# One opening block, half of its maxima moved into the first attention, key items packed in row halves, slots rearranged

**Trace summary.** The page is one execution under the profiler, slowest core; times in us unless marked ns, Lnnn a source line. Parts: engine busy times, 40 slices in busy tenths (PEclk is TensorE's granted clock), DMA queues, the critical chain, the costliest instruction groups (busy, mean ns, idle before and its releaser), DMA issues.

```text
span 3223.8 us, 51509 instructions
## 1 busy us (share of the span) xinstructions
PE 2966.1 (92%) x16524; PEld 1296.1 (40%) x16524; DVE 1886.4 (59%) x4658; ACT 1807.2 (56%) x2146; POOL 1311.2 (41%) x1356
## 2 busy tenths in 40 slices
PE   3489999999999999989999999999999999999999
PEld 1234444434443344443444444444444434443433
DVE  3546556665566565564665655666556666566453
ACT  0044667446664566546575465744666446665576
POOL 1131364413652245513555136441364314652254
PEclk8689999999999999999999999999999999999999
DMA  3120444204431134303343033420444104431243
GB/s 97 40 57 1 112 105 105 57 16 120 116 93 37 45 105 127 82 22 83 96 118 83 1 100 102 115 63 2 115 111 103 51 22 115 127 86 31 57 121 92
DMA packets 175717, 252.40 MB, mean 78 GB/s; under 512 B 50662, under 2 KB 82294, under 8 KB 175358
## 3 DMA queue, kind: packets, MB, share of 16 engines
q1 hardware_dynamic: 175456, 249.12, 30.4%
HBM read 159.00 MB, written 12.63 MB: 53 GB/s over the span
## 4 chain that ended last, share of the span: by engine, by line
PE 81%; DVE 6%; issue 2%; ACT 1%; SPq 1%; DMA 1%; POOL 1%; POOLq 0%; ACTq 0%
PE ps L1201 16%; PE ps L1164 16%; PE ps L1219 15%; PE ps L1185 8%; PE ps L516 7%; PE ps L538 3%; PE ps L589 2%; PE ps L600 2%; PE ps L540 2%; PE ps L619 2%; PE ps L530 2%; SPq L845 1%; DMA wide<-front 1%; DVE front L645 1%; PE ps L563 1%
## 5 line engine op out<-in xcount | busy, mean ns | idle before, releaser
L1283 ACT ACTIVATE rest<-ps 128x1024 f32<-128x1024 f32 x1024 | 992.5, 1022 | 385.9 <-PE ps L1201 384.3
L1265 ACT ACTIVATE rest<-ps 128x1024 f32<-128x1024 f32 (+3 forms) x768 | 608.1, 810 | 664.9 <-PE ps L1164 652.3
L1370 POOL TENSOR_TENSOR rest<-rest 128x512 f32<-128x512 f32 x480 | 629.6, 1312 | 765.0 <-DVE rest L1319 759.9
L1201 PE MATMUL ps<-wide,w1s 98*128 98x512 f32 x2048 | 624.8, 425 | 31.0 <-ACT rest L1283 31.0
L642 DVE CUSTOM_DVE_ANT_0 rest<-ps,maskd 128x128 f32<-128x128 f32 (+3 forms) x1024 | 462.1, 488 | 300.9 <-PE ps L516 294.3
L1360 POOL TENSOR_SCALAR_AFFINE_SELECT rest<-rest 128x256 f32<-128x256 f32 x512 | 210.7, 419 | 930.6 <-ACT rest L1265 905.0
L1319 DVE SCALAR_TENSOR_TENSOR rest<-ps,b2c,wide 128x512 f32<-128x512 f32 x512 | 383.1, 748 | 301.8 <-PE ps L1219 276.9
L1219 PE MATMUL ps<-rest,w2s 128*32 128x512 f32 x4096 | 551.5, 611 | 0.6 <-ACT rest L1283 0.6
L1201 PEld LDWEIGHTS ps<-wide,w1s 98*128 98x128 f32 x2048 | 339.2, 188 | 520.0 <-ACT rest L1283 336.5
L1164 PE MATMUL ps<-wide 49*128 49x512 f32 (+3 forms) x2304 | 491.1, 519 | 15.2 <-DMA wide<-front 14.1
L645 DVE TENSOR_REDUCE front<-ps 128x1 f32<-128x512 f32 x512 | 329.6, 685 | 140.7 <-PE ps L516 134.8
(11 more groups left out here) (134 smaller groups left out, 2369.6 us busy)
## 6 DMA issues: line engine op xcount, KB each, us to landing
wide<-gate_rows SPq DMA_DIRECT2D x1024, 128.0 KB, 2.8
wide<-front SPq DMA_DIRECT2D x480, 64.0 KB, 2.0
wide<-front SPq DMA_DIRECT2D x192, 128.0 KB, 2.3
ao<-in_x SPq DMA_DIRECT2D x16, 512.0 KB, 4.8
heads<-front SPq DMA_DIRECT2D x64, 128.0 KB, 2.4
xs<-in_x SPq DMA_DIRECT2D x16, 512.0 KB, 5.1
out<-xs SPq DMA_DIRECT2D x16, 512.0 KB, 3.5
wide<-ao SPq DMA_DIRECT2D x96, 64.0 KB, 2.3
```

The source lines that it names most:

```text
L1201: mm = pe.matmul(bank(2 * (u % 2) + k), L.w1s[:, e, :], L.x2[:, c, 4 * j + 2 * p + k, :], start=True, stop=True)
L1265: nc.scalar.activation(L.pt[:, u % PTS, :, f:HALF], L.ps[:, 2 * (u % 2):2 * (u % 2) + 2, 0:HALF - f], ACT.Exp, scale=SCALE).then_inc(S["c_ ...
L1283: nc.scalar.activation(L.hm[:, u % HM, :], bank(2 * (u % 2), 2), ACT.Gelu).then_inc(S["e_gelu"], 1)
L1370: g.tensor_tensor(dst, dst, L.gy[:, k % GY, :], ALU.add).then_inc(S["e_add"], 1)
```

**Timings so far.**

| | us |
|---|---|
| time, median of two | 3229.07 (3226.04 to 3232.1) |
| profiled execution, its own time | 3225.86 |
| its span in the trace | 3223.8 |
| TensorE matmuls busy | 2966.1 (92% of the span) |
| VectorE busy | 1886.4 (59%) |
| ScalarE busy | 1807.2 (56%) |
| GpSimd busy | 1311.2 (41%) |

**Computes.**

```python
mod = (_silu(c) @ wmod).reshape(8, 6, 1, 256)
sa, ca, ga, sb, cb, gb = (mod[:, j] for j in range(6))
ga = (2 * (ga >= 0) - 1) * jnp.maximum(jnp.abs(ga), 0.25)   # gb likewise
x = x + ga * attn(_layernorm(x) * (1 + ca) + sa)
x = x + gb * ffn(_layernorm(x) * (1 + cb) + sb)

# attn(x)
kv_c = x @ W_kv
kv_c = kv_c * rsqrt(mean(kv_c * kv_c) + EPS) * g_kv
q_c = x @ W_q
k = concat(heads(kv_c @ W_kdec), rope(heads(x @ W_krope)))
q = concat(heads(q_c @ W_qdec), rope(heads(q_c @ W_qrope)))
out = softmax(causal(q k^T / sqrt(48))) @ heads(kv_c @ W_vdec)
return out @ W_o

# ffn(x)
t = (x @ Wm + bm).reshape(-1, 32)
topw, topi = top_k(softmax(t @ expert_emb), 2)
eo = gelu(t @ W1[e] + b1[e]) @ W2[e] + b2[e]                # for every expert e
out = (take(eo, topi) * topw).sum(experts).reshape(x.shape) @ Wo + bo
```

**Change tried.** The two blocks before the main one become one (opening). Loads are split by need: the condition vector, the first third of the modulation's weights and x, then the weights of the front, on the sync queue, and those of the experts on ScalarE's queue. The modulation of shift and scale is made first, the rest behind the front, and so is the split of the first expert weights. The opening's ring has five banks. Maxima of group 0, second half (16 pairs) go from the opening to slots 0 to 6 of the first attention; in that image eight pairs of group 1 move to later slots and those of groups 2 and 3 go three to a slot.

In every image the latent keys of both token halves stand on partitions 0 to 63 and 64 to 127 of one tile, so that kvt, sum, std, kc and v each handle both halves in one item. The last reduction of maxima is an item of its own (rmax), ahead of the row's transpose. Slots of the output projection, routing and front move by one to three; the routing exponential (exp) stands two slots behind the items that it was with. Transfers of rotary queries and keys have semaphores of their own, and GpSimd does the slots' items ahead of its expert addition. Removed lines of the two old blocks are left out below.

```diff
-USES = {"pair": 2, "stats": 0, "xn": 0, "tlo": 0, "chain": 0, "exp": 0}
+USES = {"pair": 2, "kc": 2, "v": 2, "rmax": 0, "stats": 0, "xn": 0, "tlo": 0, "chain": 0, "exp": 0}
...
+    if kind == "kc":
+        R.wait(pe, L, ("std",))
+        cols = slice(item[1] * P, (item[1] + 1) * P)
+        outs = [ring_write(pe, L, R, item, c) for c in range(2)]
+        for c in range(2):
+            rows = slice(KVR * c, KVR * c + KVR)
+            pe.matmul(outs[c], L.wkvd[rows, 0, cols], L.kvt[rows, :], start=True, stop=True).then_inc(S[R.filled], 1)
+        return
+    if kind == "v":
+        R.wait(pe, L, ("std",))
+        outs = [ring_write(pe, L, R, item, c) for c in range(2)]
+        for t in range(2):
+            tokens = slice((2 * item[1] + t) * P, (2 * item[1] + t + 1) * P)
+            for c in range(2):
+                rows = slice(KVR * c, KVR * c + KVR)
+                mm = pe.matmul(outs[c][:, t * C:(t + 1) * C], L.kvt[rows, tokens], L.wkvd[rows, 1, :], start=True, stop=True)
+                if t:
+                    mm.then_inc(S[R.filled], 1)
+        return
...
+    elif kind == "kvt":
+        R.wait(pe, L, ("ht", 1, CH - 1))
+        for k in range(CH):
+            for c in range(2):
+                mm = pe.matmul(out[KVR * c:KVR * c + KVR, :], L.wkvs[:, k, :], L.ht[:, k, half(c)], start=(k == 0),
+                               stop=(k == CH - 1))
...
-        R.wait(pe, L, ("kvt", 1))
-        for t in range(NT):
-            mm = pe.matmul(out[:, t:t + 1], L.kvsq[t // 4][:, t % 4 * P:(t % 4 + 1) * P], L.ones64[:, :], start=True, stop=True)
+        R.wait(pe, L, ("kvt",))
+        for t in range(4):
+            mm = pe.matmul(out[:, 2 * t:2 * t + 2], L.kvsq[:, t * P:(t + 1) * P], L.halves[:, :], start=True, stop=True)
...
     elif kind == "std":
-        c = item[1]
         pe.wait_ge(S["f_ks"], 1)
         for t in range(4):
-            mm = pe.matmul(out[0:KVR, t * P:(t + 1) * P], L.kstd[:, 4 * c + t:4 * c + t + 1].broadcast_to([P, KVR]),
-                           L.ident[:, :], start=True, stop=True)
-    elif kind == "kc":
-        h, c = item[1:]
-        R.wait(pe, L, ("std", c))
-        mm = pe.matmul(out, L.wkvd[:, 0, h * P:(h + 1) * P], L.kvt[:, half(c)], start=True, stop=True)
-    elif kind == "v":
-        R.wait(pe, L, ("std", item[1] // 2))
-        for t in range(2):
-            tile = 2 * item[1] + t
-            mm = pe.matmul(out[:, t * C:(t + 1) * C], L.kvt[:, tile * P:(tile + 1) * P], L.wkvd[:, 1, :],
-                           start=True, stop=True)
+            for c in range(2):
+                mm = pe.matmul(out[KVR * c:KVR * c + KVR, t * P:(t + 1) * P],
+                               L.kstd[:, 4 * c + t:4 * c + t + 1].broadcast_to([P, KVR]), L.ident[:, :], start=True, stop=True)
...
+    elif kind == "rmax":
+        g = item[1]
+        R.wait(v, L, ("pair", g, *PAIRS[1][-1]))
+        v.tensor_reduce(L.mxf, L.mx1[:, g, :, :], AX.X, ALU.max).then_inc(S["c_mf"] if g else S["f_mf"], 1)
     elif kind == "row":
         g, c = item[1:]
-        if c:
-            R.wait(v, L, ("pair", g, *PAIRS[1][-1]))
-            v.tensor_reduce(L.mxf, L.mx1[:, g, :, :], AX.X, ALU.max).then_inc(S["c_mf"] if g else S["f_mf"], 1)
...
-        if r in (4, 12):
-            g.wait_ge(S["p_mv2"] if R.rope0 else S["f_mv0"], 16 * 2 * HG)
+        if r in (4, 6, 12, 14):
+
+            g.wait_ge(S[("p_m" if R.rope0 else "f_m") + "qk"[isk] + ("2" if R.rope0 else "0")], 16 * HG)
...
+def opening(nc, e):
...
     items = [("ht", c, j) for c in range(2) for j in range(CH)]
+    items += [("kvt",), ("qct", 0), ("qct", 1), ("sum",), ("rope", 0), ("rope", 1), ("std",), ("qc", 0, 0), ("qc", 0, 1)]
+    items += [("kc", 0), ("rope", 2), ("rope", 3), ("v", 0), ("v", 1), ("qc", 1, 0), ("qc", 1, 1), ("kc", 1)]
     items += [("rope", r) for r in range(4, 8)]
+    maxima = []
+    for g, c in ((0, 0), (1, 0)):
+        maxima += [("pair", g, *p) for p in PAIRS[c]] + [("row", g, c)]
+    R = Ring(items + maxima, (3, 4, 5, 6, 7), "f_p", {"v": "f_v", "a": "f_a"}, 0, FRONT_MOVED, e.junk_b, {}, True)
+    early = [
+        (e.wqs[:, :, :], e.w_q.rearrange("(k p) n -> p k n", p=P)),
+        (e.wkvs[:, :, :], e.w_kv.rearrange("(k p) n -> p k n", p=P)),
+        (e.wqr[:, :], e.w_qrope), (e.cos[:, :], e.cos_t), (e.sin[:, :], e.sin_t),
+        (e.wqc[:, :], e.w_qdec), (e.wkr[:, :, :], e.w_krope.rearrange("(k p) n -> p k n", p=P)),
+    ] + [(e.wkvd[KVR * k:KVR * k + KVR, n, :], w) for k in range(2) for n, w in enumerate((e.w_kdec, e.w_vdec))] \
+        + [(e.gkv[KVR * k:KVR * k + KVR, :], e.g_kv.rearrange("(p o) -> p o", o=1)) for k in range(2)]
+    late = [
+        (w1t[96:97, :, :], e.b1.unsqueeze(0)), (w1t[97:98, :, :], e.b1.unsqueeze(0)),
+    ] + [(w1t[FD * k:FD * k + FD, :, :], e.w1.rearrange("e d i -> d e i")) for k in range(3)] + [
+        (e.wos[:, :, :], e.w_o.rearrange("(k p) n -> p k n", p=P)),
+        (e.wms[:, :, :], e.wm.rearrange("(k p) n -> p k n", p=P)),
+        (e.wfs[:, :, :], e.wo.rearrange("(k p) n -> p k n", p=P)),
+        (e.w2s[:, :, :], e.w2.rearrange("e i o -> i e o")),
+        (e.bmc[:, :], e.bm.rearrange("(k p) -> p k", p=P)),
...
+    consts = 5 + NE + 2
+
     with nc.Block() as block:
+        @block.sync
+        def _(sp):
+            sp.dma_start(ct_[:, 0, :], e.cvec[:, 0:P].rearrange("b p -> p b")).then_inc(e.s_cv, 16)
+            sp.dma_start(ct_[:, 1, :], e.cvec[:, P:C].rearrange("b p -> p b")).then_inc(e.s_cv, 16)
+            sp.dma_start(wmo[:, :, 0:HALF], wmod[:, :, 0:HALF]).then_inc(e.s_w0, 16)
+            load_rows_in(sp, e, 0)
+            for dst, src in early:
+                sp.dma_start(dst, src).then_inc(e.s_w, 16)
+            sp.wait_ge(e.s_pv, 2)
+            sp.dma_start(e.mod_dram[:, 0:2, :].rearrange("b j c -> b (j c)"), mrow[:, 0:HALF]).then_inc(e.s_wm, 16)
+            sp.wait_ge(e.s_wm, 16)
+            load_shift(sp, e, 0)
+            sp.dma_start(wmo[:, :, HALF:], wmod[:, :, HALF:]).then_inc(e.s_w1, 16)
+            front_queries(sp, e, R)
+            front_keys(sp, e, R)
+            front_second(sp, e)
...
+            norm_power(g, e)
+            front_ones(g, e)
+            g.wait_ge(e.s_w, 16 * len(early))
+            for item in items + maxima:
+                item_pool(g, e, R, item)
+
+        @block.scalar
+        def _(act):
+            act.wait_ge(e.s_cv, 32)
+            nc.scalar.activation(cs_[:, :, :], ct_[:, :, :], ACT.Silu).then_inc(e.s_pa, 1)
+            for dst, src in late:
+                act.dma_start(dst, src).then_inc(e.s_wl, 16)
+            for item in items + maxima:
+                item_scalar(act, nc, e, R, item)
+
...
         def _(pe):
+            def modulation(n):
+                for k in range(CH):
+                    mm = pe.matmul(e.bank(n)[0:B, :], cs_[:, k, :], wmo[:, k, n * HALF:(n + 1) * HALF],
+                                   start=(k == 0), stop=(k == CH - 1))
+                mm.then_inc(e.s_pp, 1)
+
+            pe.wait_ge(e.s_pa, 1)
+            pe.wait_ge(e.s_w0, 16)
+            modulation(0)
+            pe.wait_ge(e.s_c, consts)
             for item in items:
+                if item[0] in ("kvt", "rope"):
+                    pe.wait_ge(e.s_w, 16 * len(early))
+                if item == ("sum",):
+                    pe.wait_ge(e.s_ph, 1)
+                if item == ("kc", 0):
+                    pe.wait_ge(e.s_pk, 1)
+                item_matmuls(pe, e, R, item)
+            pe.wait_ge(e.s_w1, 16)
+            modulation(1)
+            modulation(2)
+            for item in maxima:
+                item_matmuls(pe, e, R, item)
 
         @block.vector
         def _(v):
+            v.wait_ge(e.s_c, consts)
+            v.tensor_reduce(e.halves[:, :], e.ident[:, :].rearrange("p (c k) -> p c k", c=2), AX.X,
+                            ALU.add).then_inc(e.s_ph, 1)
+            v.wait_ge(e.s_pp, 1)
+            v.tensor_copy(mrow[:, 0:HALF], e.bank(0)[0:B, :]).then_inc(e.s_pv, 1)
+            v.wait_ge(e.s_pv, 1)
+            v.tensor_scalar(m[:, 1, :], m[:, 1, :], 1.0, None, ALU.add).then_inc(e.s_pv, 1)
+            norm_stats(v, e)
+            norm_rows(v, e)
+            v.wait_ge(e.s_w, 16 * len(early))
+            v.tensor_scalar(e.wkvd[:, :, :], e.wkvd[:, :, :], e.gkv[:, 0:1], None, ALU.mult).then_inc(e.s_pk, 1)
             for item in items:
+                item_vector(v, e, R, item)
...
+            v.wait_ge(e.s_wl, 16 * len(late))
+            v.tensor_copy(w1h, w1t).then_inc(e.s_pw, 1)
+            v.wait_ge(e.s_pw, 1)
+            v.tensor_tensor(w1l, w1t, w1h.bitcast(F32), ALU.subtract).then_inc(e.s_pw, 1)
+            v.wait_ge(e.s_pp, 3)
+            v.tensor_copy(mrow[:, HALF:], e.bank(1, 2)[0:B, :]).then_inc(e.s_pm, 1)
+            v.wait_ge(e.s_pm, 1)
+            v.tensor_scalar(m[:, 4, :], m[:, 4, :], 1.0, None, ALU.add).then_inc(e.s_pm, 1)
+            v.tensor_scalar(g1, ga, -1.0, None, ALU.mult).then_inc(e.s_pm, 1)
```

(193 more changed lines are left out.)

136 lines of the change are left out of this document (72 added, 64 removed).

**Effect.** Run time went down by 5.1%.

The changed kernel took 3074.59 us (median of 11, 3063.43 to 3099.56) against 3244.62 us before (median of 10, 3226.04 to 3260.04): 0.9493 of the time, 95% interval 0.9454 to 0.9533.

A forecast was written before the change was run, and what follows sets the result against it. TensorE was taken to bound the steady images. Opening with moved pairs net minus 50 us, packing 50 and waits 48 sum to minus 148, of which about 130 was taken: 3100 us, range 3055 to 3162.

The forecast's parts named there:

- Opening: Before the first scores: loads split by need, halved maxima with five buffers, packing; scores start near 108 us, not 171.94.
- Sixteen pairs into the first attention: First attention: sixteen wider pairs of maxima enter where TensorE is nearly full, adding 14 us.
- Packing: Every image: keys and values in two row halves run side by side, saving about 7 us an image, 50 in seven.
- Waits: Row transposes (6.0 us an image) and first-layer matmuls (4.0) wait less: 6 of the 10 saved, 48 in eight.
- Sum: Whole kernel: terms add to minus 148 us, about 130 taken, since freed TensorE time can become waits on VectorE.
- steady images: Images bounded by TensorE: 50 us saved by side-by-side halves in seven, 48 by shorter waits in eight.
- The strongest rival: Slots stall TensorE some 10 us an image, packed halves do not overlap, opening gives 50 back: 3259 us; slower 0.03.

**Why the prediction was right, and where its terms were off.**

The forecast, 3100 us within 3055 to 3162, held: 3074.59 measured. The main causes are the opening, 74.2 us shorter in the traces, and the expert stage, 11.0 us shorter in each of seven images, most of it packing: with the key items alone unpacked again the expert stage was 7.4 us longer, some 52 in seven, and the total 74. Against them stands a loss that was sized far too low, 47 us in the first attention.

- *Opening.* Forecast: first scores near 108 instead of 171.94, by about 30 us through loads in order of need, 35 through half the maxima with five buffers, 7 through packing, less 8 for expert constants. Measured 97.73. The first scaling starts 32 us earlier (27.93 against 59.82); no run put the old order of loads back, so this is read from the timelines alone. The maxima stage went from 60 to 15 us, a gain of 45 where 35 was said. With all 32 pairs in it and five buffers it lasted 33 us: some 27 of the 45 come from the buffers, 18 from the pairs that left. The constants, with the rest of the modulation, cost 10.8. With the key items unpacked the opening was 6 to 8 us longer, as said.
- *Sixteen pairs into the first attention.* Forecast plus 14, "where TensorE is nearly full". This is the term that failed. Measured plus 47.3 (176.8 to 224.1): TensorE was busy 36 us longer and idle 11 longer, at a mean clock of 0.79 instead of 0.95. With the pairs put back into the opening the first attention took 177.3 us, the opening 16 to 18 more, and the total fell by 23, from 3085.13 to 3061.9. The matmuls of sixteen pairs are only some 8.5 us, estimated from the profile of the kernel before (768 pairs busy for 406.8 us, 0.53 a pair). What was not counted is that pairs wait for VectorE's reductions (15.2 us there, 3.7 in the same attention before), that the scores wait 5.4 us for the transfer of the moved pairs' row, and above all that TensorE is at half clock for an estimated 94 us instead of 18. At half clock the other matmuls of the attention slow down too: of the 36 us of busy time 19 are the pairs' and 17 all others'. Which of the waits brings the clock down was not tested, and the half clock varies: in two other traces with the same items the attention took 214.3 and 216.4 us at a mean clock of 0.85, still 37 and 39 more than with the pairs put back. This part of the change is a loss.
- *Packing.* Forecast 7 us an image. Measured: busy time of the five key items from 17.0 to 8.6 us, and 7.4 us of expert stage by unpacking. Right. The Trainium skill ("TensorEngine Tiling (Array Packing)", Overview) gives up to twice the rate where the contraction is 64 or less; the trace agrees, 4.5 to 2.3 us for the key decoding.
- *Waits.* Forecast: 6 us an image saved, out of the row transposes' wait for the reduction (6.0) and the first expert layer's for ScalarE (4.0). The sum came near, 2.7 to 3 us of a typical attention and some 3.6 of the expert stage beyond packing, but not by the stated way. Of the rows' wait in an attention (5.0) most came back as waits of the next pairs (from 1.0 to 3.8 us for one reduction, from 2.9 to 3.6 for the other). With the reduction late again, and the attention's routing exponential early, the attention took 7.4 us more nevertheless: TensorE is then at half clock for 23.9 us instead of 10.2. Which of the two does it was not separated, though the rows' wait of 5.3 us that came back points to the reduction. Other moves of the attention take about 4.7 of that back, as it stood at 177.8 before and at 182.5 with these two undone. Delaying the exponential of the expert stage did nothing (196.4 us with it back against 197.0), and with all routing items in their old slots the expert stage was 196.6, though the first layer's wait for ScalarE was back at 4.0. What the last 3.6 us of the expert stage come from stays open: the new order of the front's items and GpSimd's new order were not tried alone.
- *Sum.* Minus 148 by terms, of which 130 were forecast; minus 129 in the traces: opening 10 better than its term, first attention 33 worse, steady images 103 (78.6 and 24.2) where 98 was said. That 130 and 129 agree is luck in part (by the medians the gain is 170): the 18 us were held back for freed time that turns into waits on VectorE, and what used them up was the first attention's 33, less the 10 and 5 won elsewhere. Of its 47 us an estimated 27 are clock (36 of busy time less 8.5 of the pairs' own), 11 idle.

The strongest rival, packed halves that do not overlap and slots that stall TensorE, did not come: each packed pair of halves runs in half the time, and no steady image is longer than before (the second: 372.1 us against 386.0).
